# A DLRM tower with compressed interaction: three more split tiles, new orders of the engines, longer lead-in matmuls

**Trace summary.** How to read it: one execution, slowest core, us unless ns; L and a number is a source line. 1 busy time by engine, 2 the same in 40 slices (tenths; PEclk the granted TensorE clock), 3 DMA queues, 4 the chain that set the end, 5 groups by cost and what they waited for, 6 DMA issues and landing times.

```text
span 1261.0 us, 13329 instructions
## 1 busy us (share of the span) xinstructions
PE 1217.4 (97%) x4276; PEld 772.1 (61%) x4276; DVE 1126.9 (89%) x933; ACT 782.2 (62%) x903; POOL 1012.4 (80%) x519
## 2 busy tenths in 40 slices
PE   2799999999999999999999999999999999999988
PEld 2566666665666666666666666666666666665655
DVE  2589999999999999999999999999999999999773
ACT  1466666676665667666566766666776656676552
POOL 7678888888888888888888888888888888883543
PEclk9799999999999999999999999999999999999999
DMA  6875666665556655556665555676565667654400
GB/s 170 164 144 108 124 134 137 118 109 112 110 107 133 137 110 105 108 106 124 136 136 116 95 107 104 132 137 133 86 117 103 115 134 135 113 107 102 89 1 1
DMA packets 79504, 143.59 MB, mean 114 GB/s; under 512 B 45634, under 2 KB 51130, under 8 KB 75211
## 3 DMA queue, kind: packets, MB, share of 16 engines
q1 hardware_dynamic: 68235, 139.55, 55.4%
q0 software_dynamic: 10240, 2.64, 2.1%
q10 hardware_dynamic: 960, 0.55, 0.2%
HBM read 138.43 MB, written 4.26 MB: 113 GB/s over the span
## 4 chain that ended last, share of the span: by engine, by line
PE 90%; ACT 4%; issue 2%; DMA 2%; POOL 1%; ACTq 0%; DVE 0%; SPq 0%; DVEq 0%; POOLq 0%
PE acc L616 34%; PE acc L627 17%; PE acc L628 16%; PE acc L629 16%; PE acc L610 3%; ACT hb L736 2%; DMA xa<-x_rows 1%; PE misc L651 1%; PE misc L646 1%; PE misc L645 1%; POOL xg L405 1%; DMA lx<-x_rows 1%; PE misc L647 1%; ACT r L736 0%; ACT zh L733 0%
## 5 line engine op out<-in xcount | busy, mean ns | idle before, releaser
L415 POOL TENSOR_TENSOR zl<-zs,zh 128x1536 fp32r<-128x1536 f32 x192 | 672.9, 3505 | 141.6 <-ACT zh L733 140.2
L616 PE MATMUL acc<-zp,wp 128*128 128x512 f32 (+1 forms) x1088 | 513.3, 598 | 13.6 <-ACT r L736 8.5
L627 PE MATMUL acc<-zh,ws 128*128 128x512 f32 (+1 forms) x896 | 429.6, 479 | 3.8 <-DVE zl L508 3.8
L405 POOL DMA_INDIRECT xg<-in_table,index x320 | 338.0, 1056 | 84.4 <-issue 80.6
L496 DVE TENSOR_TENSOR zs<-xa,hb 128x1536 f32<-128x1536 f32 x192 | 335.6, 1748 | 62.7 <-issue 50.0
L628 PE MATMUL acc<-zl,ws 128*128 128x512 f32 (+1 forms) x896 | 356.0, 397 | 0.0
L629 PE MATMUL acc<-zh,ws 128*128 128x512 f32 (+1 forms) x896 | 355.2, 396 | 0.0
L733 ACT CAST zh<-zs 128x1536 fp32r<-128x1536 f32 x192 | 283.0, 1474 | 112.0 <-DVE zs L496 87.1
L736 ACT ACTIVATE hb<-acc,bias 32x512 f32<-32x512 f32 (+1 forms) x384 | 248.4, 647 | 120.1 <-PE acc L629 112.4
L616 PEld LDWEIGHTS acc<-zp,wp 128*128 128x128 f32 (+1 forms) x1088 | 203.0, 191 | 181.9 <-issue 148.6
L733 ACT CAST zh<-zd 128x1024 fp32r<-128x1024 f32 (+1 forms) x160 | 162.5, 1016 | 203.4 <-DVE zd L501 187.0
(11 more groups left out here) (55 smaller groups left out, 256.6 us busy)
## 6 DMA issues: line engine op xcount, KB each, us to landing
xa<-x_rows SPq DMA_DIRECT2D x124, 640.0 KB, 17.1
ly<-x_rows SPq DMA_DIRECT2D x93, 320.0 KB
lx<-x_rows SPq DMA_DIRECT2D x93, 160.0 KB
xg<-in_table,index POOLq DMA_INDIRECT x320, 5.4
x_rows<-xt SPq DMA_DIRECT2D x64, 40.0 KB, 1.7
xa<-x_rows SPq DMA_DIRECT2D x8, 320.0 KB, 7.8
wt<-in_wt SPq DMA_DIRECT2D x2, 512.0 KB
xa<-in_w SPq DMA_DIRECT2D x1, 960.0 KB, 7.9
```

The source lines that it names most:

```text
L405: nc.gpsimd.indirect_dma_start(xg[:, c % K, m, :], None, io["table"], bass.IndirectOffsetOnAxis(index[:, c, m:m + 1].bitcast(U32), 0)).the ...
L415: nc.gpsimd.tensor_tensor(zl[:, slot, 0:op.tiles], zs[:, POOL_NO[op, c] % POOL_RING, 0:op.tiles], zh[:, slot, 0:op.tiles].bitcast(F32), AL ...
L616: last = nc.tensor.matmul(out, wp[layer][:, at + j, :], zp[0:rows, n % PLAIN_RING, j, :], start=(first and j == 0), stop=(final and j == o ...
L627: nc.tensor.matmul(out, low, zhj, start=(first and j == 0), stop=False)
```

**Starting point.**

| what | value |
|---|---|
| median of 3 runs | 1263.17 us (1261.58 to 1263.68) |
| profiled execution: own time, span | 1262.86 us, 1261.0 us |
| busy: PE, DVE, POOL, ACT | 1217.4 (97%), 1126.9 (89%), 1012.4 (80%), 782.2 us (62%) |
| granted TensorE clock, mean of the span | 0.989 |
| the same in the first 60 us | 0.86 |
| chain of waits that ended last: PE, ACT, issue, DMA | 90%, 4%, 2%, 2% |
| PE waiting in front of plain matmuls for ACT's reading of `acc` | 8.5 us in 9 waits, longest 5.3 us |

**Computes.**

```python
x = stack([tbl_f[ids[:, f]] for f in range(39)], axis=1)      # (1024, 39, 16), f32
h, outs = x, []
for i in range(3):                                            # S = 128
    Wr = W[i].reshape(39, h.shape[1], 128)
    out = relu(einsum('bfd,bgd,fgs->bsd', x, h, Wr) + b[i][None, :, None])
    if i != 2:
        h, direct = out[:, :64], out[:, 64:]
    else:
        direct = out
    outs.append(direct)
z = sum(concatenate(outs, axis=1), axis=-1)                   # (1024, 256)
a = relu(concatenate([z, dense_ctx], axis=1) @ W_top1 + b_top1)
a = relu(a @ W_top2 + b_top2)
y = a @ W_top3
```

**Patch.** Of the 45 full tiles of a chunk, 31 instead of 28 are split: pool ops have 19 instead of 18 tiles in seven calls instead of six, dve ops 12 instead of 10 in seven instead of five, plain ops 14 instead of 17, in nine calls as before. All engines get new orders (the lists from which the semaphore counts are made, left out here, follow them). On TensorE layer 1 of chunk c+1 stands in front of the last four operations of layer 2 of chunk c. The lead-in matmuls (`keep_warm`) go from 20 to 26 and from 24 to 38. The first loads of layer 0 are divided in another way; `wt1d` and `dense` move to partitions 96 to 111, `wt1d` into the tensor of `xt`.

```diff
 M1, M2 = 512, 256
 T1, T2 = M1 // P, M2 // P
-DENSE = 16
+DENSE, DENSE_AT = 16, 96
 BATCH_CHUNKS = 7
 BATCH_FIRST = (0, 7, 14, 21, 28, CHUNKS)
...
-L0_LOADS, L0_LOADS_FIRST, L0_LOADS_REST = 6, 12, 12
+L0_LOADS, L0_LOADS_FIRST, L0_LOADS_REST = 6, 12, 6
...
 F0a = Op("plain", 0, 0, 0, 1)
-D0a = Op("dve", 0, 0, 1, 2)
-F0b = Op("plain", 0, 0, 3, 1)
-F0c = Op("plain", 0, 0, 4, 3)
-D1a = Op("dve", 1, 0, 0, 2)
-P1a = Op("pool", 1, 0, 2, 3)
-F1a = Op("plain", 1, 0, 5, 1)
-P1b = Op("pool", 1, 0, 6, 3)
+D0a = Op("dve", 0, 0, 1, 1)
+F0b = Op("plain", 0, 0, 2, 1)
+F0c = Op("plain", 0, 0, 3, 1)
+D0b = Op("dve", 0, 0, 4, 1)
+F0d = Op("plain", 0, 0, 5, 1)
+F0e = Op("plain", 0, 0, 6, 1)
+F1a = Op("plain", 1, 0, 0, 2)
+D1a = Op("dve", 1, 0, 2, 2)
+P1a = Op("pool", 1, 0, 4, 3)
+F1b = Op("plain", 1, 0, 7, 2)
 D1b = Op("dve", 1, 1, 0, 2)
-P1c = Op("pool", 1, 1, 2, 3)
-D1c = Op("dve", 1, 1, 5, 2)
-F1b = Op("plain", 1, 1, 7, 3)
+P1b = Op("pool", 1, 1, 2, 3)
+P1c = Op("pool", 1, 1, 5, 3)
+F1c = Op("plain", 1, 1, 8, 2)
 E1 = Op("half", 1, 0, 9, 1)
-P2a = Op("pool", 2, 0, 0, 3)
-F2a = Op("plain", 2, 0, 3, 1)
-F2b = Op("plain", 2, 0, 4, 3)
-P2b = Op("pool", 2, 1, 0, 3)
-D2a = Op("dve", 2, 0, 7, 2)
-F2c = Op("plain", 2, 1, 3, 2)
-P2c = Op("pool", 2, 1, 5, 3)
-F2d = Op("plain", 2, 1, 8, 2)
+P2a = Op("pool", 2, 1, 0, 2)
+D2a = Op("dve", 2, 1, 2, 2)
+P2b = Op("pool", 2, 1, 4, 3)
+F2a = Op("plain", 2, 1, 7, 3)
+P2c = Op("pool", 2, 0, 0, 2)
+D2b = Op("dve", 2, 0, 2, 2)
+P2d = Op("pool", 2, 0, 4, 3)
+D2c = Op("dve", 2, 0, 7, 2)
 E2 = Op("half", 2, 0, 9, 1)
-L0_UV = {F0a: (1, 1), D0a: (1, 2), F0b: (0, 0), F0c: (0, 1)}
+L0_UV = {F0a: (0, 0), D0a: (1, 1), F0b: (0, 1), F0c: (0, 2), D0b: (1, 2), F0d: (0, 3), F0e: (1, 3)}
...
-        FIRST_U, FIRST_V, REST_U, REST_V = slice(1, 2), slice(1, 4), slice(0, 1), slice(0, 1)
+        FIRST_U, FIRST_V, REST_U, REST_V = slice(0, 1), slice(0, 4), slice(1, 2), None
...
-                low(c - 1, P2c)
-                low(c, P1a)
-                low(c, P1b)
+                low(c, P2a)
                 if c >= 0:
                     gather(c + 3, range(0, 1))
-                low(c, P1c)
+                low(c, P2b)
                 if c >= 0:
-                    gather(c + 3, range(1, 9))
-                low(c, P2a)
+                    gather(c + 3, range(1, 2))
+                low(c, P2c)
                 if c >= 0:
-                    gather(c + 3, range(9, 10))
-                low(c, P2b)
+                    gather(c + 3, range(2, 3))
+                low(c + 1, P1a)
+                if c >= 0:
+                    gather(c + 3, range(3, 4))
+                low(c + 1, P1b)
+                low(c + 1, P1c)
+                low(c, P2d)
+                if c >= 0:
+                    gather(c + 3, range(4, 10))
...
             for c in STEPS:
-                product(c, D1b)
-                product(c, P1c)
-                low(c, D1b)
-                product(c, D1c)
-                product(c, F1b)
-                sums01(c - 1)
-                low(c, D1c)
+                low(c - 1, D2c)
                 product(c + 1, F0a)
                 product(c + 1, D0a)
-                sums2(c - 1)
+                product(c + 1, F0b)
+                sums01(c - 1)
                 low(c + 1, D0a)
-                product(c + 1, F0b)
                 product(c + 1, F0c)
+                product(c + 1, D0b)
                 product(c, P2a)
+                low(c + 1, D0b)
+                product(c, D2a)
+                product(c + 1, F0d)
+                product(c + 1, F0e)
+                product(c, P2b)
                 product(c, F2a)
-                product(c, F2b)
-                product(c, P2b)
-                product(c, D2a)
-                product(c, E2)
-                product(c, F2c)
                 product(c, P2c)
                 low(c, D2a)
-                product(c, F2d)
+                product(c + 1, F1a)
                 product(c + 1, D1a)
                 product(c + 1, P1a)
+                product(c, E2)
+                low(c + 1, D1a)
+                product(c + 1, F1b)
+                product(c + 1, D1b)
+                product(c + 1, P1b)
+                low(c + 1, D1b)
+                product(c + 1, P1c)
+                product(c + 1, F1c)
+                product(c, D2b)
+                product(c, P2d)
+                low(c, D2b)
                 product(c + 1, E1)
-                product(c + 1, F1a)
-                low(c + 1, D1a)
-                product(c + 1, P1b)
+                product(c, D2c)
+                sums2(c - 1)
...
                 if first and c == 0 and layer == 0:
                     pe.wait_ge(x_stored[0], STORES * 16)
-                    keep_warm(20)
+                    keep_warm(26)
                 if first and c == 0 and layer == 1:
-                    keep_warm(24)
+                    keep_warm(38)
...
             for c in STEPS:
-                matmuls(c, P1c)
-                matmuls(c + 1, F0a)
                 if (c, 1) in MLP_AT:
                     pe.wait_ge(xt_copied, min(c + 2, CHUNKS))
                     mlp(*MLP_AT[c, 1])
+                matmuls(c + 1, F0a)
                 matmuls(c + 1, F0b)
-                transpose(c + 2)
+                matmuls(c + 1, D0b)
                 matmuls(c + 1, F0c)
                 matmuls(c + 1, D0a)
-                matmuls(c, F2b)
+                matmuls(c + 1, F0e)
+                matmuls(c + 1, F0d)
+                matmuls(c, P2a)
                 matmuls(c, F2a)
+                matmuls(c, D2a)
+                matmuls(c, P2b)
+                transpose(c + 2)
+                matmuls(c, P2c)
+                matmuls(c + 1, D1a)
+                matmuls(c + 1, F1b)
+                matmuls(c + 1, F1a)
                 if (c, 3) in MLP_AT:
                     pe.wait_ge(xt_copied, min(c + 3, CHUNKS))
                     mlp(*MLP_AT[c, 3])
-                matmuls(c, P2a)
-                matmuls(c, F2c)
-                matmuls(c, P2b)
-                matmuls(c, D2a)
-                matmuls(c, F2d)
-                matmuls(c, P2c)
-                matmuls(c + 1, D1a)
+                matmuls(c + 1, P1a)
+                matmuls(c + 1, F1c)
+                matmuls(c + 1, D1b)
+                matmuls(c + 1, P1b)
+                matmuls(c + 1, P1c)
                 matmuls(c, E2)
                 matmuls(c + 1, E1)
-                matmuls(c + 1, P1a)
-                matmuls(c + 1, F1a)
-                matmuls(c + 1, P1b)
-                matmuls(c + 1, D1b)
-                matmuls(c + 1, F1b)
-                matmuls(c + 1, D1c)
+                matmuls(c, D2b)
+                matmuls(c, P2d)
+                matmuls(c, D2c)
...
             for c in STEPS:
-                summed0(c)
-                high(c, P1a)
-                high(c, P1b)
-                high(c, D1b)
-                high(c, P1c)
+                maps_turned(2, c, 1)
+                high(c + 1, D0b)
                 summed2(c - 1)
-                high(c, D1c)
-                high(c + 1, D0a)
+                high(c, P2a)
+                high(c, D2a)
+                summed1(c)
                 maps_straight(2, c)
-                maps_turned(2, c, 1)
+                high(c, P2b)
+                maps_turned(1, c + 1, 0)
+                maps_straight(1, c + 1)
+                maps_turned(1, c + 1, 3)
+                high(c, P2c)
+                maps_turned(1, c + 1, 2)
                 if (c, 1) in MLP_AT:
                     mlp(*MLP_AT[c, 1])
-                maps_turned(2, c, 3)
-                maps_turned(2, c, 0)
-                high(c, P2a)
-                maps_turned(2, c, 2)
-                summed1(c)
-                maps_turned(1, c + 1, 3)
-                high(c, P2b)
+                high(c + 1, D1a)
                 maps_turned(1, c + 1, 1)
-                maps_turned(1, c + 1, 0)
-                high(c, D2a)
+                summed0(c + 1)
+                high(c + 1, P1a)
                 copy_xt(c + 2)
-                maps_straight(1, c + 1)
-                high(c, P2c)
-                maps_turned(1, c + 1, 2)
-                high(c + 1, D1a)
+                high(c + 1, D1b)
+                high(c + 1, P1b)
+                high(c + 1, P1c)
+                high(c, D2b)
                 if (c, 3) in MLP_AT:
                     mlp(*MLP_AT[c, 3])
+                high(c, P2d)
+                high(c, D2c)
+                maps_turned(2, c + 1, 0)
+                high(c + 2, D0a)
+                maps_turned(2, c + 1, 2)
+                maps_turned(2, c + 1, 3)
```

More of the change, by code:

```diff
@@ L78 @@
-E2 = Op("half", 2, 0, 9, 1)
-L0_UV = {F0a: (1, 1), D0a: (1, 2), F0b: (0, 0), F0c: (0, 1)}
[L82 to L95, removed]
+P2a = Op("pool", 2, 1, 0, 2)
+D2a = Op("dve", 2, 1, 2, 2)
@@ new lines @@
+P2b = Op("pool", 2, 1, 4, 3)
[4 more added lines that the diff above has]
+D2c = Op("dve", 2, 0, 7, 2)
+E2 = Op("half", 2, 0, 9, 1)
```

(27 more changed lines are left out.)

**Predicted.** The prediction took TensorE to set the pace, about 37 us a chunk, with VectorE having about 1.9 us to spare. It summed 1263 - 14 - 3 - 2 + 9 to about 1253 us, range 1241 to 1270.

**After the run.** Change in run time: +5.2%.

The changed kernel took 1328.7 us (median of 4 runs, 1327.83 to 1331.62) against 1263.4 us for the kernel before (median of the 4 runs beside these): ratio 1.0523, 95% interval 1.0502 to 1.0543. It is 65 us slower, and the forecast of 1253 us (1241 to 1270) missed.

What follows compares the result with a forecast made beforehand.

Steps and rivals of the forecast that it cites:

- TensorE's saving: On TensorE, three plain tiles a chunk become split ones, each 0.15 us cheaper, over 32 chunks: about 14 us less.
- VectorE's own work becomes about 36.5 us a chunk: On VectorE, more and smaller calls add 1.4 us a chunk, reaching about 36.5 us, which TensorE would need too.
- Handovers: Rings and handovers between engines have no slack, and TensorE waits for the accumulator: 8 to 9 us of the gain lost.
- The accumulator's handover: Layer 2 of chunk c ends before layer 0 of c+2, same accumulator: TensorE waits about 1 us for ScalarE's ReLU.
- Lead-in: Before the steady stretch, longer lead-in matmuls hold the clock for passes of 0.63 against 0.40 us: some 3 us back.
- Tail: At the end, matmuls of chunk 30 cover part of the wait for chunk 31's maps: perhaps 2 us gained.
- The strongest way to slower: VectorE sets the pace, plus the accumulator's wait every chunk: 37.4 us a chunk, about 1275 us; any slower result 0.24.

**Why the prediction was wrong.**

The main cause of the 65 us is a stall of VectorE that the forecast didn't have. In the new order two products of layer 0 that read both factors from SBUF (`lx` and `ly`) run while GpSimd subtracts a low part. In the trace such a pair takes 3.88 instead of 1.28 us; over all plain products of layer 0 the excess is 77.7 us. With one factor of the pair read from PSUM, and everything else as changed, the kernel took 1262.4 instead of 1328.7 us; with one of GpSimd's gathers moved in front of the subtraction, so that the pair runs beside gathers in all but three chunks, it took 1267.2 us. The Trainium skill, SBUF — State Buffer, § SBUF: two separate sides, calls the port pair that VectorE and GpSimd share "an exclusive lock, not a bandwidth split", which a VectorE operation with two SBUF inputs needs against a GpSimd operation that reads SBUF. The traces agree: the excess is 2.60 us beside a subtraction of 2.39 us, and none beside gathers (0.69 us a call) or with a factor in PSUM (at most 0.693 us).

Point by point:

- TensorE's saving, three tiles at 0.15 us in 32 chunks, 14 us: the mechanism was right, the size too large. With the gather moved, VectorE's wait for one buffer of plain products removed, and its sum of layers 0 and 1 cut to a quarter, TensorE was busy 99.5% and a chunk took 36.90 us, against 37.17 before; its busy time fell by 0.29 us a chunk, 9 us in all. Where the rest of the 14 us went, no run shows. (The price of a plain tile came from three that start at 616.22 us in the kernel before. The split pass behind them starts at 618.39 and not, as it was read, at 618.78; but from it to the next pass it is 0.40 us more than between later ones, and with this the three come to 2.57 us, so the price stands.)
- VectorE's own work becomes about 36.5 us a chunk: this step failed. The prices of single calls were right (0.60 and 1.13 us), and so was the count; with one factor of the pair in PSUM VectorE was busy 36.4 us a chunk. But the prices were taken to hold at every place in the order. The missing term is 2.4 us a chunk, nearly all of it for the two stalled products. Of the 1.9 us a chunk that VectorE had to spare the new calls take 1.4, so the rest couldn't take it in, and a chunk took 39.34 us. The profile before had a hint: a product of layer 0 of 0.95 instead of 0.67 us at the tail of a subtraction, and that kernel ran the others beside gathers.
- Handovers, 8 to 9 us of loss: the size was about right, the wait was another. With the gather moved a chunk took 37.2 us, as long as before, so all of TensorE's saving, 9 us, was held back. Cutting some 0.7 us a chunk from VectorE's sum of layer 2, or from that of layers 0 and 1, gave nothing (1265.7 and 1267.7 us); with the second of these cuts, and VectorE's wait for one of the three buffers of plain products removed, it was 1258.3 us.
- The accumulator's handover, about 1 us wherever no MLP piece stands between: it exists, but it is rare. In the changed kernel TensorE waits there 5.5 us in all, in 7 waits of at most 0.8 us.
- Lead-in, 3 us: wrong. The passes did get faster (0.39 instead of 0.63 us), but VectorE reached chunk 1 at 69.76 instead of 63.46 us, waiting for a transfer. ScalarE's copy of chunk 1's transposed vectors, from which that transfer starts, ends in the new order at 52.69 instead of 45.07 us; that this is the reason was read from the trace and not tried by itself. With the short lead-in put back (and the gather moved) the time was 1266.2 against 1267.2 us.
- Tail, 2 us, because matmuls of chunk 30 cover part of the wait for chunk 31's maps: right. TensorE's wait in front of layer 2 of chunk 31 is 3.03 instead of 5.25 us. This was read from the traces and not tried by itself.
- The strongest way to slower named the right engine, VectorE, but the wrong addition to it, the accumulator's handover, and so ended at 1275 us.

**What to carry to other kernels.**

When a list of operations is reordered, the price of a call is not enough; ask what runs beside it on the other engines. Here VectorE's products with two SBUF inputs belonged beside GpSimd's gathers, not beside its subtractions, or needed one input in PSUM. And when two engines both come near full, follow the circle of waits through a short ring of buffers: here, with the stall gone, it held a step at 37.1 us, where TensorE's own work was 36.8 us.

**What the runs showed of the hardware.**

A float32 product of VectorE with both inputs in SBUF stands for the whole of a GpSimd subtraction that reads two SBUF inputs (up to 3.29 us instead of 0.68, beside 2.39 us), where the same product with one input in PSUM takes 0.69 us, and gathers issued by GpSimd don't hold it up (0.69 us). In the trace the stalled product begins 0.33 us ahead of the subtraction (626.34 and 626.67) and is held nonetheless; whether it really started first or only its record did, no run here tells.
